# A new order of the instructions on five queues of a recommendation tower, and other PSUM banks

**Profiler page.** One profiled execution on the slowest core, in us unless ns is written; L12 is line 12 of the kernel. 1 busy time (PEld: TensorE's weight loads), 2 busy tenths in 40 slices (PEclk: granted clock), 3 DMA queues, 4 the chain that ended last, 5 costly groups with the idle time before them and its releaser, 6 DMA issues.

```text
span 187.3 us, 4351 instructions
## 1 busy us (share of the span) xinstructions
PE 165.3 (88%) x1644; PEld 110.7 (59%) x1659; DVE 143.4 (77%) x384; ACT 80.2 (43%) x145; POOL 119.0 (64%) x124
## 2 busy tenths in 40 slices
PE   0897566986699999999779999999999999999993
PEld 0363335443455675566646566777776767778881
DVE  0436759994999899999967699999779998963230
ACT  3479595788028503535101342334161324471313
POOL 5878787778778777877878777777877872000000
PEclk9999998899699999999999999999999999999999
DMA  6999999999988999979988998668511110000000
GB/s 198 420 371 398 384 388 390 393 390 375 342 228 310 403 394 387 376 252 314 278 243 239 395 382 277 138 117 201 214 25 28 28 28 20 2 3 0 0 0 0
DMA packets 13269, 43.70 MB, mean 233 GB/s; under 512 B 3056, under 2 KB 3968, under 8 KB 13120
## 3 DMA queue, kind: packets, MB, share of 16 engines
q1 hardware_dynamic: 9392, 39.42, 59.4%
q0 software_dynamic: 3712, 3.81, 8.0%
q10 hardware_dynamic: 144, 0.19, 0.3%
HBM read 43.14 MB, written 0.27 MB: 232 GB/s over the span
## 4 chain that ended last, share of the span: by engine, by line
PE 54%; POOL 15%; DVE 13%; DMA 9%; issue 7%; ACT 1%; DVEq 0%; ACTq 0%
POOL rows L430 15%; PE ph L1220 12%; PE ph L1224 10%; PE ph L1221 10%; DMA rows<-tab,front 4%; DVE mid_sums L507 3%; DMA stage<-middle 3%; PE ph L1240 3%; PE ph L1244 3%; PE ph L1241 3%; PE s L1169 2%; DVE picked L565 2%; DMA front<-front_rows 2%; PE g L1199 2%; DVE z L618 2%
## 5 line engine op out<-in xcount | busy, mean ns | idle before, releaser
L430 POOL DMA_INDIRECT rows<-tab,front x68 | 69.6, 1024 | 22.1 <-issue 20.1
L440 POOL DMA_INDIRECT rows<-tab,front x48 | 46.8, 976 | 14.6 <-issue 14.6
L1220 PE MATMUL ph<-z_hi,w_hi 126*128 126x512 f32 (+1 forms) x96 | 43.8, 456 | 2.8 <-DVE mid_rest L482 2.6
L1224 PE MATMUL ph<-z_lo,w_hi 126*128 126x512 f32 (+1 forms) x96 | 38.2, 398 | 1.2 <-issue 1.2
L1221 PE MATMUL ph<-z_hi,w_lo 126*128 126x512 f32 (+1 forms) x96 | 38.2, 397 | 0.0
L1220 PEld LDWEIGHTS ph<-z_hi,w_hi 126*128 126x128 f32 (+1 forms) x96 | 18.5, 193 | 10.4 <-issue 4.6
L538 DVE TENSOR_SCALAR hots<-hots,front 125x2048 bf16<-125x2048 bf16 x28 | 20.8, 754 | 2.8 <-ACT hots L878 2.7
L1224 PEld LDWEIGHTS ph<-z_lo,w_hi 126*128 126x128 f32 (+1 forms) x96 | 18.3, 191 | 6.0 <-issue 1.7
L929 ACT CAST z_hi<-z 126x512 fp32r<-126x512 f32 (+1 forms) x24 | 14.9, 620 | 15.5 <-DVE z L618 15.2
L1221 PEld LDWEIGHTS ph<-z_hi,w_lo 126*128 126x128 f32 (+1 forms) x96 | 18.5, 193 | 2.6
L618 DVE TENSOR_TENSOR z<-factors,g 126x512 f32<-126x512 f32 (+1 forms) x18 | 12.2, 682 | 6.2 <-PE g L1199 3.6
(11 more groups left out here) (121 smaller groups left out, 247.4 us busy)
## 6 DMA issues: line engine op xcount, KB each, us to landing
stage<-middle SPq DMA_DIRECT2D x17, 800.0 KB
hots<-shelf_scratch SPq DMA_DIRECT2D x17, 512.0 KB, 7.9
stage<-early SPq DMA_DIRECT2D x3, 768.0 KB
stage<-middle SPq DMA_DIRECT2D x3, 750.0 KB
stage<-early SPq DMA_DIRECT2D x3, 640.0 KB
rows<-tab,front POOLq DMA_INDIRECT x116, 3.5
slot_b<-slot_scratch SPq DMA_DIRECT2D x8, 224.0 KB, 6.4
stage<-early SPq DMA_DIRECT2D x3, 512.0 KB
```

The costliest lines, as they stand in the source:

```text
L430: pool.indirect_dma_start(rows[:, slot, i, :], None, gathered[i], bass.IndirectOffsetOnAxis(ap=idc[:, n, i:i + 1], axis=0)).then_inc(rows_ ...
L440: pool.indirect_dma_start(rows[:, slot, i, :], None, gathered[i], bass.IndirectOffsetOnAxis(ap=idc[:, n, i:i + 1], axis=0)).then_inc(rows_ ...
L1220: pe.matmul(ph[m][:, :], hi, z_hi[0:n, zi, :], start=(k == 0), stop=False)
L1224: mm = pe.matmul(ph[m][:, :], hi, z_lo[0:n, zi, :], start=False, stop=(k == KCH - 1))
```

**Starting point.**

| what | value |
|---|---|
| time, median of 3 runs (lowest, highest) | 188.98 us (188.57, 189.47) |
| the profiled execution's own time | 189.13 us |
| its span | 187.3 us |
| mean granted TensorE clock | 0.982 |
| TensorE matmul busy | 165.3 us (88%), 1644 matmuls |
| VectorE busy | 143.4 us (77%) |
| GpSimd busy | 119.0 us (64%), 116 gathers |
| ScalarE busy | 80.2 us (43%) |
| moved by DMA | 43.70 MB |

**Computes.**

```python
e = jnp.stack([tbl_0[ids[:, 0]], ..., tbl_38[ids[:, 38]]], axis=1)
# in _L0_rec_ref(e):
s = jnp.sum(x, axis=-1)
z = s[:, _ROW] * s[:, _COL]            # _ROW, _COL = np.triu_indices(39, k=1)
h = jnp.concatenate([z, dense_ctx], axis=1)        # 2048 x 757
h = jnp.maximum(h @ W_top1 + b_top1, 0.0)          # 757 x 512
h = jnp.maximum(h @ W_top2 + b_top2, 0.0)          # 512 x 256
y = h @ W_top3                                     # 256 x 1
```

**Patch.** The calls on the SyncE, VectorE, ScalarE and TensorE queues stand in a new order, and many use another of the banks G0, G1, S0, S1 and X3; the waits that guard the banks on TensorE are renewed to fit. GpSimd's program is unchanged, and so is every called function. No call is added or dropped. The model that the order was searched with had later landings of the gathers and a wider spacing between them. The diff is cut to the first loads, to VectorE's and TensorE's programs around the first L1, and to TensorE's last chunk.

```diff
@@ -352,24 +352,24 @@
                 sp.dma_start(out[c * TILES:(c + 1) * TILES, :], y_sb[0:P:LANE, c, :]).then_inc(y_out, 16)
 
             load_ids()
+            load_lanes()
             load_table(0, 0)
-            load_lanes()
             load_table(0, 1)
             load_table(0, 2)
             load_table(0, 3)
-            load_dense()
             load_table(1, 0)
+            load_weights()
             load_table(1, 1)
             load_table(1, 2)
-            load_weights()
             load_table(1, 3)
             load_table(2, 0)
             load_table(2, 1)
             load_table(2, 2)
             load_table(2, 3)
+            load_weights2()
             load_middle(0, 0)
-            load_weights2()
             load_select()
+            load_dense()
             load_middle(0, 1)
             load_middle(0, 2)
             load_middle(0, 3)
...
@@ -631,231 +631,231 @@
                                          ).then_inc(h1_low_ready, 1)
 
             ids()
+            hot(0, 0)
             mid_ids()
-            hot(0, 0)
-            split_dense()
             hot(0, 1)
             hot(0, 2)
             split_tables(0)
+            slot_copy(0, 4, G1)
+            hot(0, 3)
             sum_a(0, 0)
-            pick(0, 0, G0)
-            pick(0, 1, X3)
-            slot_copy(0, 4, S0)
-            slot_copy(0, 5, S1)
             split_w1(0)
-            hot(0, 3)
-            slot_copy(0, 6, S0)
+            pick(0, 0, S0)
+            pick(0, 1, G0)
+            split_w1(1)
+            slot_copy(0, 5, S0)
             hot(0, 4)
+            pick(0, 2, S1)
+            split_w1(2)
+            split_w1(3)
+            split_tables(1)
+            slot_copy(0, 6, S1)
+            hot(0, 5)
             sum_a(0, 1)
-            split_tables(1)
-            pick(0, 2, X3)
+            split_w1(4)
+            split_w1(5)
             pick(0, 3, S1)
-            split_w1(1)
-            split_w1(2)
-            hot(0, 5)
             hot(0, 6)
-            split_w1(3)
             split_tables(2)
-            pick(0, 4, G0)
+            mid_hot(0)
+            pick(0, 4, X3)
             pick(0, 5, S0)
-            pick(0, 6, G1)
-            split_w1(4)
-            mid_hot(0)
+            pick(0, 6, S1)
             split_w2()
+            split_dense()
             sum_a(0, 2)
-            split_w1(5)
             multiply(0, 0, S0)
-            multiply(0, 1, G1)
-            multiply(0, 2, S1)
+            hot(1, 0)
+            multiply(0, 1, G0)
             z_low(0, 0)
+            multiply(0, 2, S0)
             z_low(0, 1)
-            hot(1, 0)
-            sum_a(0, 3)
+            pick(1, 0, S1)
             split_mid(0, X3)
             row_sum(1, 0, 0)
-            pick(1, 0, S1)
-            mid_pick(0, 0, 0, 1, G1, 1)
+            mid_pick(0, 0, 0, 1, S0, 1)
             row_sum(1, 0, 1)
+            mid_pick(0, 1, 0, 1, S1, 2)
+            dve.wait_ge(mid_picked_ready, 1)
+            mid_pick(0, 2, 0, 1, S0, 3)
+            hot(1, 1)
             row_sum(1, 1, 0)
-            mid_pick(0, 1, 0, 1, S0, 2)
+            dve.wait_ge(mid_picked_ready, 2)
+            mid_pick(0, 3, 0, 1, G1, 4)
+            sum_a(0, 3)
             z_low(0, 2)
-            dve.wait_ge(mid_picked_ready, 1)
-            mid_pick(0, 2, 0, 1, G1, 3)
+            split_a(0)
             row_sum(1, 1, 1)
             sum_b(0, 0)
-            dve.wait_ge(mid_picked_ready, 2)
-            mid_pick(0, 3, 0, 1, S0, 4)
-            sum_b(0, 1)
-            split_a(0)
             row_sum(1, 2, 0)
             row_sum(1, 2, 1)
...
@@ -1254,432 +1254,434 @@
...
+            spread(1, 4, G1)
+            pe.wait_ge(z_ready, 1)
+            sel(0, 2, S0)
+            mid_sum(0, 2, X3)
+            pe.wait_ge(shelf_copied, 34)
+            spread(1, 5, G1)
+            look(1, 0, S1)
+            mid_sum(0, 3, X3)
+            pe.wait_ge(shelf_copied, 35)
             spread_slots(1, 4, G1)
-            pe.wait_ge(slot_copied, 8)
-            spread(1, 1, G0)
-            pe.wait_ge(shelf_copied, 30)
-            sel(0, "FE", S1)
-            pe.wait_ge(early_ready, 1)
-            sel(0, 0, S0)
-            pe.wait_ge(slot_copied, 9)
-            sel(0, 1, G1)
-            mid_sum(0, 1, X3)
-            pe.wait_ge(factor_ready, 1)
-            sel(0, 2, S1)
-            pe.wait_ge(z_ready, 1)
-            spread(1, 2, S0)
-            pe.wait_ge(shelf_copied, 31)
-            spread(1, 3, G0)
-            mid_sum(0, 2, X3)
-            pe.wait_ge(z_ready, 3)
-            spread(1, 4, S1)
-            spread(1, 5, G1)
-            mid_sum(0, 3, X3)
-            pe.wait_ge(shelf_copied, 34)
-            look(1, 0, S1)
-            pe.wait_ge(shelf_copied, 35)
-            spread(1, 6, G1)
-            spread_slots(1, 5, G0)
-            spread(1, 7, S0)
+            pe.wait_ge(z_ready, 2)
+            spread(1, 6, G0)
             pe.wait_ge(mid_calc, 2)
             L1(0, 0, 0)
+            pe.wait_ge(z_ready, 3)
+            mid_look(0, 0, 0, 1, S0)
+            pe.wait_ge(picked_ready, 8)
+            spread(1, 7, S1)
             pe.wait_ge(shelf_copied, 36)
-            mid_look(0, 0, 0, 1, G1)
+            spread_slots(1, 5, G0)
             L1(0, 0, 1)
+            pe.wait_ge(shelf_copied, 37)
+            mid_look(0, 1, 0, 1, S1)
+            pe.wait_ge(mid_picked_ready, 1)
+            mid_look(0, 2, 0, 1, S0)
+            pe.wait_ge(slot_copied, 9)
+            spread(1, 8, G1)
             L1(0, 0, 2)
-            pe.wait_ge(shelf_copied, 37)
-            mid_look(0, 1, 0, 1, S0)
+            L1(0, 0, 3)
+            pe.wait_ge(shelf_copied, 38)
+            mid_look(0, 3, 0, 1, G1)
             pe.wait_ge(slot_copied, 10)
-            spread(1, 8, G0)
-            L1(0, 0, 3)
-            pe.wait_ge(mid_picked_ready, 1)
-            mid_look(0, 2, 0, 1, G1)
+            spread(1, 9, G0)
+            pe.wait_ge(mid_picked_ready, 2)
+            spread(1, 10, S1)
             L1(0, 1, 0)
-            pe.wait_ge(shelf_copied, 38)
-            spread_slots(1, 6, G0)
-            pe.wait_ge(picked_ready, 8)
-            spread(1, 9, S1)
-            pe.wait_ge(mid_picked_ready, 2)
-            mid_look(0, 3, 0, 1, S0)
             L1(0, 1, 1)
-            pe.wait_ge(shelf_copied, 39)
-            spread(1, 10, S1)
             pe.wait_ge(mid_picked_ready, 3)
-            spread(1, 11, G1)
+            spread(1, 11, S0)
             L1(0, 1, 2)
-            pe.wait_ge(mid_picked_ready, 4)
-            spread(1, 12, S0)
+            pe.wait_ge(shelf_copied, 40)
+            spread(1, 12, S1)
+            turn_a(0, G0)
             L1(0, 1, 3)
-            pe.wait_ge(shelf_copied, 40)
-            spread(1, 13, S1)
-            pe.wait_ge(shelf_copied, 42)
-            turn_a(0, S0)
             L1(0, 2, 0)
             pe.wait_ge(late_a_ready, 1)
-            spread(1, 14, S0)
-            pe.wait_ge(slot_copied, 11)
-            sel(0, "FL", G0)
+            spread(1, 13, G0)
+            pe.wait_ge(shelf_copied, 42)
+            sel(0, "FL", S1)
+            look(1, 1, S0)
+            pe.wait_ge(mid_picked_ready, 4)
+            spread(1, 14, G1)
...
+            sel(3, 2, G0)
             L1(3, 0, 0)
             L1(3, 0, 1)
-            pe.wait_ge(z_ready, 19)
-            sel(3, 2, S0)
             y(2)
             L1(3, 0, 2)
+            pe.wait_ge(early_ready, 4)
+            turn_a(3, S1)
             L1(3, 0, 3)
-            pe.wait_ge(z_ready, 20)
-            turn_a(3, G1)
             L1(3, 1, 0)
+            pe.wait_ge(z_ready, 21)
+            sel(3, "FL", G0)
+            sel(3, 3, S0)
             L1(3, 1, 1)
-            pe.wait_ge(mid_picked_ready, 60)
-            sel(3, "FL", G0)
-            pe.wait_ge(late_a_ready, 4)
-            sel(3, 3, G1)
+            sel(3, 4, G1)
             L1(3, 1, 2)
-            pe.wait_ge(z_ready, 21)
-            turn_b(3, S0)
             L1(3, 1, 3)
-            pe.wait_ge(factor_ready, 11)
-            sel(3, 4, G0)
-            sel(3, "F5", S1)
-            pe.wait_ge(z_ready, 22)
-            sel(3, 5, G1)
             L1(3, 2, 0)
             L1(3, 2, 1)
             L1(3, 2, 2)
+            pe.wait_ge(z_ready, 23)
+            sel(3, "F5", G1)
             L1(3, 2, 3)
             L1(3, 3, 0)
             L1(3, 3, 1)
             L1(3, 3, 2)
+            turn_b(3, S0)
             L1(3, 3, 3)
             L1(3, 4, 0)
+            pe.wait_ge(late_b_ready, 4)
+            sel(3, 5, S0)
```

More of the change, by code:

```diff
@@ L704, in _ @@
[L704 to L708, removed]
+            pick(1, 4, S1)
             hot(1, 5)
-            multiply(0, 5, G0)
             row_sum(3, 0, 0)
+            multiply(0, 5, S0)
+            pick(1, 5, G1)
+            hot(1, 6)
             z_low(0, 5)
-            pick(1, 3, S1)
-            pick(1, 4, S0)
-            hot(1, 6)
             row_sum(3, 0, 1)
+            row_sum(3, 1, 0)
+            pick(1, 6, G1)
@@ L726, in _ @@
```

(323 more changed lines are left out.)

477 lines of the change are left out of this document (190 added, 287 removed).

**After the run.** Change in run time: +1.4%.

The changed kernel is slower. Over 9 runs each its median is 191.84 us (189.67 to 200.24) against 188.98 us; the ratio is 1.0141, with a 95% interval of 1.0092 to 1.0191. Each kernel's ratio is to the kernel before, run beside it: its median was 189.15 us beside the first four experiments and 187.79 us beside the last two. The profiled execution of the changed kernel took 191.22 us, with a span of 189.4 us.

What follows compares the result with a forecast made beforehand. TensorE was taken to bound the kernel from about 48 us on. Gains of 2.65 + 1.6 + 0.5 = 4.75 us gave 184.2 us; with 1.2 us taken back, 185.4 us, between 183.2 and 188.6 us.

Steps and rivals of the forecast that it cites:

- The hole ahead of the first L1: Before the first L1 matmul, TensorE waits 2.65 us for split_mid(0), behind sum_a(0, 3) on VectorE; all 2.65 us should go.
- the low clock behind it: Behind the first hole the granted clock is 0.50 for 3.2 us; the lost half, 1.6 us, comes back.
- TensorE bounds the kernel from about 48 us on: TensorE is busy all 10 us at full clock in 140 to 150 us, so its idle time or lowered clock moves the end.
- The third hole: About 1.0 us in 90 to 92.5 us, following the order of row sums and middle-table landings; half, 0.5 us, gained.
- The 1.2 us taken back for misplaced waits: Allowance of 1.2 us against the gain: new orders, early weights delaying table pieces, and VectorE nearly full from 60 us on.
- The rival: Early weights delay pieces, holding up sum_lanes(0); L1 starts some 1.5 us later, kernel takes 190.5 us; slower given 0.12.

Runs made afterwards that it cites:

- the first four experiments: Kernel before, sum_a(0, 3) moved: 188.51 us; changed kernel with load_slots(3) ahead: 188.44 us, with old second half of SyncE queue: 190.62 us, with half middle-table pieces: 188.37 us.
- the last two: Changed kernel with load_slots(3) ahead and half pieces of three middle tables: 184.66 us; kernel before with load_slots(3) behind load_mid_shelves(3): 195.03 us.

**Why the prediction was wrong.**

**The main cause of the slower time** is one place in the SyncE queue. The change puts the load of chunk 3's slots (numbers that VectorE's `pick` compares) behind a load of the mid shelves (what the one-hots of the middle tables are made from), which waits until about 123 us; the slots are issued at 124.89 us instead of 118.66 us, VectorE stands 2.66 us for them and TensorE 1.80 us. With that one load put back ahead, the changed kernel took 188.44 us, 0.9991 of the kernel before (0.9936 to 1.0046), where the whole change has 1.0141 (1.0092 to 1.0191). The kernel before with only that load moved behind took 195.03 us, 1.0389 of itself. So the fault is enough to slow a kernel, and once it is mended no loss is left that clears the noise.

It is not all of the error. The forecast was 185.4 us, and with the slots put back the changed kernel is still at 188.44 us, no faster than the kernel before: the gain that was forecast did not come.

The Trainium skill, page "TensorE: Matmul & The Clock Gate", in its opening table, has the queue of VectorE as strictly first in, first out. The trace agrees: while pick(3, 0) waited 2.66 us, VectorE started nothing else.

**The hole ahead of the first L1 (2.65 us): right in itself.** The prediction held that VectorE's split_mid(0), which frees an accumulator bank, was blocked by a sum over gathered rows in front of it. With the change the first L1 starts at 45.47 us and not at 48.31 us, 2.84 us earlier.

**The step that failed: that this hole and the low clock behind it (1.6 us) move the end, since "TensorE bounds the kernel from about 48 us on".** A TensorE that is busy for 10 of 10 us shows only that nothing it needs is late at its present pace. It doesn't show how much slack there is in what feeds it, and the runs found too little. With the sum alone moved in the kernel before, that kernel took 188.51 us, ratio 0.9989 (0.9943 to 1.0035): the first L1 came 2.5 us earlier, then VectorE waited 2.76 us for the next gathered rows and TensorE 2.46 us for VectorE, with a granted clock of 0.51 for 3 us after; the last 1.1 us of the gain went in an idle stretch that ends at 97.7 us in both kernels and has no wait to its name in the profile. In the changed kernel the first L1 is 2.84 us ahead, and in 60 to 70 us TensorE has 2.17 us of idle time that the kernel before did not have: 1.41 us for pieces of middle tables and 0.76 us for ScalarE. With only half of each piece of three middle tables loaded, and the slots put back, the kernel took 184.66 us, ratio 0.9845 (0.9793 to 0.9897), 1.5% less than with the slots put back alone. So the loads take back at least a good part of it.

**The low clock was not saved.** The stretch at 0.50 behind 48.3 us is gone; in the profiled execution another, 0.60 in 94 to 98 us, follows a hole of 1.84 us in front of the last middle piece, and the mean granted clock is 0.982 before and after. It is no fixed price of the new order: with the slots put back, the profiled execution had a hole of 0.60 us there and no low clock behind it, though nothing was moved ahead of that place, and its mean was 0.982 again. The same page of the Trainium skill, "What's actually happening", says that the clock comes down to half when the array has been idle and back to full after sustained work; the two levels, 1.2 and 2.4 GHz, are what 0.50 and 1.00 of the trace show.

**The third hole (0.5 us to be gained in 90 to 92.5 us) did not shrink.** It was 1.02 us, for the last piece of the last middle table, and is 1.84 us after. The piece is issued earlier, at 82.37 us instead of 86.37 us, and yet first used later, at 93.36 us instead of 92.39 us. In the new queue the slots of chunk 2 and five loads of shelves of 512 KB go out within 5 us behind it; before, it was the slots and one load of shelves. With the old order of that part of the queue the wait was absent from the profile, but the kernel took 190.62 us, ratio 1.0025 (0.9963 to 1.0086), no less than with the slots put back alone. That the loads behind the piece delay it is not tested apart.

**The 1.2 us taken back for misplaced waits** named only VectorE's order and the early weights. The late half of the SyncE queue changes too (in a part of the diff that is not shown above), and the wait that each of its loads makes is in the kernel's text; the prediction didn't weigh it. That is the second fault: a load behind a blocked load is blocked, whatever its own semaphores say. The slots' own condition, the last pick of chunk 2, was met by 118.2 us, and they were issued at 124.89 us.

**The rival** that the prediction gave, that early weights delay the first tables and with them the first L1, so that the kernel takes 190.5 us, did not happen: the first L1 came earlier. The time ended on its side for another reason.

What stays open: about 1 us of the 2.8 us that the slots' place is worth isn't tied to a wait, and the early half of the queue was not tried apart. The half pieces were run in the changed kernel only, so it is not shown that the kernel before would gain less from them.

**What to carry to other kernels.**

When a hole is closed, follow each engine to its next wait on a transfer, and ask how early that transfer lands; the gain is at most the slack there. A full engine in the profile tells nothing of that slack. Read an issuing queue like an engine's program: for each load, the last semaphore of every load in front of it counts too, so put the load that is released first (here the slots, by the last pick) ahead of the one released later (the mid shelves, by the last look).

**What the runs showed of the hardware.**

- Holes of one length did not cost the same. In the changed kernel TensorE's idle 1.84 us up to 93.36 us was followed by a mean granted clock of 0.60 in 94 to 98 us; its idle 1.80 us up to 136.42 us was followed by 1.00. With the sum over gathered rows alone moved in the kernel before, idle 2.46 us up to 56.53 us was followed by 0.51 for 3 us and idle 2.41 us up to 97.77 us by 1.00, in one execution. The hole of 2.65 us in the kernel before was followed by 0.50 for about 3 us.
- The same slots' transfer (four times 224 KB) took 6.7 us from issue to landing when it was issued right behind the mid shelves in the changed kernel, and 10.1 us so in the kernel before; it took 4.1 us when it was issued 5 us ahead of them with the queue empty, and 4.8 us where the kernel before has it, 7 us ahead of them (medians).
- Half the size hardly brought a transfer in sooner: the last piece of the middle tables was first used 11.0 us after its issue in the changed kernel and 10.5 us after it with half of each piece loaded, against 6.0 us in the kernel before, where fewer loads were issued right behind it. TensorE stood waiting for it each time.
